# Full-height bias products, regrouped key products, expert products in pairs, and a new order of stages in a three-layer tower

### Which function is being tuned?

```python
# token layer: masked neighbour sum, MLP with layer norm
h = silu(layernorm(concat(atom[x], (mask * dist) @ neigh[x] * w_rd) @ w1 + b1)) @ w2 + b2
# phase attention on n = layernorm(h); all sums over tokens are causal
content, values, key_ph = n @ mc_w + mc_b, n @ ve_w + ve_b, tanh(n @ cpe_w + cpe_b) * pi
ao      = gelu([n, pos] @ hop_w1) @ hop_w2          # 4 heads: phases ("center") and a width
gate    = sigmoid(gelu(n @ sg_w1) @ sg_w2)
st_ph   = tanh(gelu([n, running_mean(n @ kce_w)] @ ksk_w1) @ ksk_w2) * pi
out1    = sum_k cos(q_ph - pos_k) * content_k, weighted over 5 offsets and 4 heads
out2    = sum_k cos(key_ph - st_ph_k) * gate_k * values_k / sqrt(running_sum(gate))
h = h + n + layernorm(out1 + out2) @ out_w + out_b
# 8 experts, the best 2 of each token, on m = layernorm(h)
y = sum over chosen e of gelu(m @ W1[e] + b1[e]) @ W2[e] + b2[e]
h = h + y
```

### Which lines change?

The bias products of `joint` use all 128 rows: the left operand is the first column of the identity, broadcast, and the right one the whole tile `vk_b`. In P1 the last two joints come ahead of the products for hop and gate. The first 10 products on `spin` of P1 become 14, four at its end go. The key transposes of group 0 (C0, first stage) move behind P1's third stage. Q1's first stage (weights: L1303 to L1307) and second stage (angle base: L1314) move between the chunks of C0. Group 1's key transposes and their copies move ahead of X0's second stage. On ScalarE the absolute value in Q1 comes one stage later, the arctangent comes after two of the eight scalings of L509, and of group 0's two copies of `xp1` the second comes a stage later. The first three expert products of group 0 run in the stretch that held products on `spin`, in banks 4, 5 and 3, and from the fifth on group 0's hidden blocks are made two at a time.

```diff
--- before.py
+++ after.py
@@ -80,8 +80,8 @@
        ("tie", P, E)]
 
 
-ORDER = ("T0 T0 T0 T0 T1 T1 T0 T0 T1 T0 T1 P0 P0 T1 P0 T1 Q0 P0 T1 W0 P0 Q0 P1 Q0 P1 Q0 C0 Q0 Q0 P1 Q0 Q0 P1 C0 "
-         "C0 P1 C0 P1 C0 Q1 C0 Q1 C0 Q1 C0 C0 X0 X0 Q1 X0 C1 Q1 Q1 X0 Q1 X0 X0 X0 X0 Q1 X0 C1 C1 X0 C1 X0 C1 "
+ORDER = ("T0 T0 T0 T0 T1 T1 T0 T0 T1 T0 T1 P0 P0 T1 P0 T1 Q0 P0 T1 W0 P0 Q0 P1 Q0 P1 Q0 Q0 Q0 P1 C0 Q0 Q0 P1 C0 "
+         "Q1 C0 P1 C0 Q1 P1 C0 C0 C0 Q1 C0 C0 X0 C1 X0 Q1 X0 Q1 Q1 X0 Q1 X0 X0 X0 X0 Q1 X0 C1 C1 X0 C1 X0 C1 "
          "X0 C1 X0 C1 X0 C1 X0 C1 X0 X1 X0 X0 X1 X0 X0 X1 X0 X0 X1 X0 X0 X1 X1 X1 X1 X1 X0 X1 X1 X1 X1 X1 X1 "
          "X1 X1 X1 X1 X1 X1 X1 X1 X1 X1").split()
 
@@ -266,6 +266,7 @@
             hid_mm hid_set y_base b2_hi b2_lo y_mm y_copied yt_mm y_set""".split()
         S = {n: sem(n) for n in names}
         hid_bank = (0, 1, 3)
+        first_bank = (4, 5, 3)
         ksk_bank = (2, 6)
         x_bank = (0, 4)
         turn_bank = (6, 4)
@@ -297,6 +298,9 @@
 
         def pair(t, c):
             return t[:, c, :, :].rearrange("p f d -> p (f d)")
+
+        def hid_rows(at):
+            return bank[first_bank[at] if at < 3 else hid_bank[at % 3]][:, :]
 
         def flat(t):
             return t.rearrange("p a b -> p (a b)")
@@ -488,13 +492,19 @@
                 act.wait_ge(S["w_pre"], g + 1)
                 nc.scalar.activation(wexp[:], wexp[:], ACT.Exp).then_inc(S["w_exp"], 1)
                 yield
-                act.wait_ge(S["kq_tanh"], g + 1)
-                act.wait_ge(S["st_tanh"], g + 1)
-                if g:
-                    act.wait_ge(S["k_feat"], 2 * g)
-                nc.scalar.activation(kph_abs[:], kph[:, g], ACT.Abs).then_inc(S["kph_abs_set"], 1)
-                yield
-
+                def magnitudes():
+                    act.wait_ge(S["kq_tanh"], g + 1)
+                    act.wait_ge(S["st_tanh"], g + 1)
+                    if g:
+                        act.wait_ge(S["k_feat"], 2 * g)
+                    nc.scalar.activation(kph_abs[:], kph[:, g], ACT.Abs).then_inc(S["kph_abs_set"], 1)
+
+                if g == 0:
+                    magnitudes()
+                yield
+
+                if g:
+                    magnitudes()
                 act.wait_ge(S["kph_abs_set"], g + 1)
                 for k in range(2):
                     for n, src, bias, scale in ((3, kph[:, g, k], None, TWO_PI / 2), (2, kph_abs[:, k], half_pi, -TWO_PI / 2)):
@@ -505,11 +515,14 @@
                 if g:
                     act.wait_ge(S["k_feat"], 2 * g + 1)
                     act.wait_ge(S["gcr_set"], 2)
-                    for t in range(8):
+                    for t in range(2):
+                        nc.scalar.mul(feat[:, g, 0, t, D:P], feat[:, g, 0, t, D:P], gcr[:, g, t:t + 1])
+                act.wait_ge(S["at_arg"], g + 1)
+                nc.scalar.activation(wscr[:, 3], wscr[:, 2], ACT.Arctan).then_inc(S["at_set"], 1)
+                if g:
+                    for t in range(2, 8):
                         ins = nc.scalar.mul(feat[:, g, 0, t, D:P], feat[:, g, 0, t, D:P], gcr[:, g, t:t + 1])
                     ins.then_inc(S["stored_q"], 1)
-                act.wait_ge(S["at_arg"], g + 1)
-                nc.scalar.activation(wscr[:, 3], wscr[:, 2], ACT.Arctan).then_inc(S["at_set"], 1)
                 yield
                 for k in range(2):
                     act.wait_ge(S["th_sum"], 2 * g + k + 1)
@@ -581,8 +594,11 @@
                 for k in range(2):
                     act.wait_ge(S["xp1_mm"], 2 * g + k + 1)
                     nc.scalar.copy(xp1[g][:, 512 * k:512 * k + 512], bank[x_bank[g] + k][:, :]).then_inc(S["xp1_set"], 1)
-                yield
-                yield
+                    if g == 0 and k == 0:
+                        yield
+                yield
+                if g:
+                    yield
                 for k in range(2):
                     act.wait_ge(S["xp2_mm"], 2 * g + k + 1)
                     nc.scalar.copy(xp2[g][:, 512 * k:512 * k + 512], bank[x_bank[g] + k][:, :]).then_inc(S["xp2_set"], 1)
@@ -605,7 +621,7 @@
                         act.wait_ge(S["hid_mm"], at + 1)
                         if at >= HB:
                             act.wait_ge(S["y_mm"], (at - HB) // 2 + 1)
-                        nc.scalar.activation(hid[:, at % HB], bank[hid_bank[at % 3]][:, :], ACT.Gelu).then_inc(S["hid_set"], 1)
+                        nc.scalar.activation(hid[:, at % HB], hid_rows(at), ACT.Gelu).then_inc(S["hid_set"], 1)
                     if n == 18 and g == 0:
                         copy_y(1)
                     yield
@@ -719,7 +735,7 @@
                 pe.wait_ge(late_in, 16)
                 if g:
                     pe.wait_ge(S["center_set"], 1)
-                    spin_products(10, 2)
+                    spin_products(14, 2)
                 pe.wait_ge(S["x_set"], g + 1)
                 if g:
                     spin_products(2, 2)
@@ -732,7 +748,7 @@
 
                 def joint(c, i):
                     if g:
-                        nc.tensor.matmul(bank[i][:, 0:VK], ones[0:1, 0:P], K["vk_b"][0:1, :], start=True, stop=False)
+                        nc.tensor.matmul(bank[i][:, 0:VK], ident[:, 0:1].broadcast_to([P, P]), K["vk_b"], start=True, stop=False)
                         pe.wait_ge(S["xt_set"], 2)
                     nc.tensor.matmul(bank[i][:, 0:VK], x_t[:, c * P:(c + 1) * P], K["vk_bd"], start=(g == 0),
                                      stop=True).then_inc(S["vk_mm"], 1)
@@ -764,9 +780,9 @@
                 joint(0, 3)
                 joint(1, 0)
                 if g:
+                    last_joints()
+                    yield
                     hop_and_gate()
-                    last_joints()
-                    yield
                     pe.wait_ge(S["h1_norm"], NG)
                     storage()
                     pe.wait_ge(S["h_mean_set"], NG)
@@ -780,7 +796,6 @@
                     pe.wait_ge(S["cos_set"], 1)
                     spin_products(3, 7)
                     pe.wait_ge(S["cos_set"], 2)
-                    spin_products(4, 7)
                 yield
                 pe.wait_ge(S["hop_set"], g + 1)
                 for c in range(NC):
@@ -865,6 +880,8 @@
                     at = g * NC + c
                     pe.wait_ge(S["qtr_set"], 2 * g + c // 2 + 1)
                     pe.wait_ge(S["ktr_set"], 2 * g + 2)
+                    if g:
+                        pe.wait_ge(S["hid_set"], 2)
                     if c:
                         pe.wait_ge(S["s_masked"], 2 * at - 1)
                     lo, hi = slice(0, D), slice(D, P)
@@ -975,16 +992,25 @@
                         mm = nc.tensor.transpose(bank[i + n][:, t * P:(t + 1) * P], f32[:, 4 * n + t, 0:2 * D], ident)
                     mm.then_inc(S["xp1_mm"], 1)
                 yield
-                if g == 0:
-                    spin_products(3, 2)
+                def first_product(n):
+                    nc.tensor.matmul(hid_rows(n), w1hi[:, n * HID:(n + 1) * HID], xp1[0][:, 0:512], start=True, stop=False)
+
+                if g == 0:
+                    pe.wait_ge(S["w1_hi"], 2)
+                    pe.wait_ge(S["ktr_set"], 4)
                     pe.wait_ge(S["at_arg"], 2)
                     spin_products(6, 2)
+                    pe.wait_ge(S["xp1_set"], 1)
+                    first_product(0)
+                    first_product(1)
                     pe.wait_ge(S["phi_set"], 2)
                     spin_products(5, 2)
                     pe.wait_ge(S["th_sum"], 4)
                     spin_products(6, 2)
                     pe.wait_ge(S["th_set"], 4)
                     spin_products(6, 2)
+                    pe.wait_ge(S["score_read"], 1)
+                    first_product(2)
                     pe.wait_ge(S["first_best"], 1)
                     spin_products(7, 2)
                 yield
@@ -1005,13 +1031,14 @@
                     k, e = n // E, n % E
                     if n == 0:
                         pe.wait_ge(S["xp2_set"], 2 * g + 1)
-                    if n == E or (n == 1 and g == 0):
+                    if n == E or (n == 4 and g == 0):
                         pe.wait_ge(S["xp2_set"], 2 * g + 2)
                     if n >= 3 or g:
                         pe.wait_ge(S["hid_set"], 16 * g + n - 2)
-                    o = bank[hid_bank[(16 * g + n) % 3]][:, :]
+                    o = hid_rows(16 * g + n)
                     toks = slice(k * 512, (k + 1) * 512)
-                    nc.tensor.matmul(o, w1hi[:, e * HID:(e + 1) * HID], xp1[g][:, toks], start=True, stop=False)
+                    if g or n >= 3:
+                        nc.tensor.matmul(o, w1hi[:, e * HID:(e + 1) * HID], xp1[g][:, toks], start=True, stop=False)
                     nc.tensor.matmul(o, w1lo[:, e * HID:(e + 1) * HID], xp2[g][:, toks], start=False,
                                      stop=True).then_inc(S["hid_mm"], 1)
 
@@ -1054,8 +1081,11 @@
                 else:
```

(7 more changed lines are left out.)

### Where does the old version spend its time?

How to read it: one execution, slowest core, us unless ns; L and a number is a source line. 1 busy time by engine, 2 the same in 40 slices (tenths; PEclk the granted TensorE clock), 3 DMA queues, 4 the chain that set the end, 5 groups by cost and what they waited for, 6 DMA issues and landing times.

```text
span 164.5 us, 2374 instructions
## 1 busy us (share of the span) xinstructions
PE 151.8 (92%) x810; PEld 85.7 (52%) x816; DVE 113.7 (69%) x339; ACT 83.6 (51%) x149; POOL 8.9 (5%) x38
## 2 busy tenths in 40 slices
PE   5899999989997999999998797999999999899991
PEld 1383465328773425447887345464675554563530
DVE  6999979977798982998679887894433798041202
ACT  3001151479298713994357548976314366645621
POOL 5301300140000000000000000000000000000000
PEclk9999999999999559999999999999999999999998
DMA  4999950300000000000000000000000000002011
GB/s 123 333 421 429 421 225 6 128 0 0 0 0 4 2 0 0 0 2 0 4 0 0 0 4 0 0 0 2 4 0 0 0 4 0 0 0 63 2 32 32
DMA packets 3779, 9.21 MB, mean 56 GB/s; under 512 B 2356, under 2 KB 2484, under 8 KB 3256
## 3 DMA queue, kind: packets, MB, share of 16 engines
q1 hardware_dynamic: 3768, 9.08, 14.8%
HBM read 8.55 MB, written 0.52 MB: 55 GB/s over the span
## 4 chain that ended last, share of the span: by engine, by line
PE 62%; DVE 28%; issue 5%; ACT 3%; POOL 0%; DVEq 0%; POOLq 0%
PE bank L1030 9%; PE bank L1014 6%; PE bank L624 5%; PE bank L1015 4%; PE bank L737 4%; PE bank L680 3%; DVE dist_sb L1155 2%; PE bank L658 2%; DVE invpos L1105 2%; PE bank L735 2%; PE bank L871 2%; PE bank L745 2%; PE bank L742 2%; DVE rs_v L1101 2%; PE bank L637 1%
## 5 line engine op out<-in xcount | busy, mean ns | idle before, releaser
L624 PE MATMUL bank<-spin 128*128 128x512 bf16 x120 | 30.0, 394 | 3.5 <-POOL spin L340 2.0
L608 ACT ACTIVATE hid<-bank 128x512 f32<-128x512 f32 x32 | 17.8, 602 | 19.3 <-PE bank L1015 19.3
L624 PEld LDWEIGHTS bank<-spin 128*128 128x128 bf16 x126 | 12.1, 101 | 18.3 <-issue 4.1
L1030 PE MATMUL bank<-hid,ffn_sb 128*64 128x512 f32 x64 | 16.4, 612 | 0.0
L1014 PE MATMUL bank<-xp,w1hi 128*128 128x512 f32 x32 | 14.6, 457 | 0.4 <-ACT xp L588 0.4
L1507 DVE TENSOR_TENSOR h<-bank,h 128x256 f32<-128x256 f32 (+1 forms) x5 | 1.8, 368 | 18.2 <-PE bank L1041 12.3
L1015 PE MATMUL bank<-xp,w1lo 128*128 128x512 f32 x32 | 12.6, 395 | 0.0
L1401 DVE TENSOR_TENSOR dist_sb<-bank,fold_sb 128x256 f32<-128x256 f32 x16 | 6.0, 419 | 7.9 <-PE bank L876 7.3
L1014 PEld LDWEIGHTS bank<-xp,w1hi 128*128 128x128 f32 x32 | 6.0, 188 | 7.5 <-ACT hid L608 3.8
L1155 DVE TENSOR_TENSOR dist_sb<-dist_sb,mask_in 128x1024 f32<-128x1024 f32 x8 | 9.2, 1218 | 0.0
L680 PE MATMUL bank<-dist_sb,neigh 128*64 128x512 f32 x32 | 9.0, 679 | 0.0
(11 more groups left out here) (275 smaller groups left out, 310.6 us busy)
## 6 DMA issues: line engine op xcount, KB each, us to landing
dist_sb<-in_dist SPq DMA_DIRECT2D x4, 1024.0 KB, 11.5
mask_in<-in_mask SPq DMA_DIRECT2D x2, 512.0 KB, 8.3
fold_sb<-in_folded SPq DMA_DIRECT2D x1, 998.0 KB, 11.3
ffn_sb<-in_ffn SPq DMA_DIRECT2D x1, 816.0 KB, 17.4
late_sb<-in_late SPq DMA_DIRECT2D x1, 728.5 KB, 16.0
mask_in<-in_mrows SPq DMA_DIRECT2D x1, 512.0 KB, 3.3
out<-h SPq DMA_DIRECT2D x8, 64.0 KB, 1.7
early_sb<-in_early SPq DMA_DIRECT2D x1, 167.0 KB, 2.3
```

Source lines behind the costliest of these rows:

```text
L608: nc.scalar.activation(hid[:, at % HB], bank[hid_bank[at % 3]][:, :], ACT.Gelu).then_inc(S["hid_set"], 1)
L624: nc.tensor.matmul(bank[i][:, :], spin[:, 0:P], spin[:, :], start=True, stop=True)
L1030: mm = nc.tensor.matmul(bank[2][j * D:(j + 1) * D, :], K["e_w2"][:, (e + j) * D:(e + j + 1) * D], hid[:, (at + j) % HB], start=False, stop ...
```

### What were the times without the change?

| what | value |
|---|---|
| median of three runs | 165.93 us (165.22 to 165.97) |
| the profiled execution: its own time, its span | 166.21 us, 164.5 us |
| TensorE busy | 151.8 us (92%), 810 matmul records |
| TensorE weight loads | 85.7 us (52%) |
| VectorE busy | 113.7 us (69%) |
| ScalarE busy | 83.6 us (51%) |
| products on `spin` (L624) | 30.0 us, 120 records |
| mean granted TensorE clock | 0.976 |

### What did the forecast say?

The prediction counted four stretches of the path to the end, with TensorE never idle in the experts: 3.0 + 1.3 + 1.1 + 1.2 = 6.6 us, so 165.9 - 6.6 = 159.3 us, between 157.3 and 162.0.

### What happened to the run time?

New time over old: 0.969, so faster.

| | kernel before | changed kernel |
|---|---|---|
| median of the first comparison | 165.57 us (163.83 to 165.97, 4 executions) | 160.03 us (159.85 to 160.67, 4 executions) |
| ratio, 95% interval | | 0.969 [0.962, 0.977] |
| the profiled execution: its own time, its span | 166.21 us, 164.5 us | 159.95 us, 158.2 us |
| all executions of this study | 39: 16 from 162.21 to 163.85 us, 23 from 165.16 to 166.22 us | 8: 7 from 159.85 to 161.56 us, one of 162.93 us |

The ratios in this document leave out executions that lie over 1.5% above the fastest of their kernel; where that hides the effect, all times are given.

The account below looks back on a forecast made before the run.

Parts of the forecast that it names:

- The one-row products halve the clock; full height keeps it up: In P1, full-height bias products were expected to keep the clock up; the whole arctangent wait of about 3.0 us goes.
- The last joints no longer stand behind hop and gate: In P1, the arctangent then comes once VectorE has made its argument; part of the same 3.0 us.
- 1.3 us from Q1's stages between the chunks: Chunks of group 0: angle base and weights fill VectorE's short waits for TensorE; 1.3 of some 2.5 us moved.
- 1.1 us from ScalarE's queue: Q1: VectorE waits 1.35 us for ScalarE's rounding; with key copies and one other out of the way, 1.1 us go.
- 1.2 us in the experts: Experts: six pairs save 1.1 us, three first products of 0.23 us leave; against new Gelu waits, 1.2 us in all.

### Why was the prediction right in size and partly wrong in cause?

Forecast was 159.3 us, a gain of 6.6 us, as the sum of 3.0 (the clock in P1), 1.3 (Q1's two stages between the chunks), 1.1 (ScalarE's queue in Q1) and 1.2 (experts). Measured was 160.03 us against 165.57 us, a gain of 5.5 us, and 6.3 us between the two profiled spans.

P1 stands for the projections of group 1, C0 for the attention chunks of group 0, Q1 for the phases of group 1, and `x` of group 1 is the tile that P1 starts from.

**The main cause.** In the first comparison about 3.0 of the 5.5 us are one fall of TensorE's granted clock in P1, which three of the four executions of the kernel before have by their times, and 2.2 us are shorter waits in three later stretches. These are measured cleanly: two traces in which the clock does not fall behind 17 us, the kernel before with only four more products on `spin` (161.8 us) and the changed kernel (159.4 us), differ by 2.4 us: 0.75 in the chunks, 1.17 in Q1, 0.33 in the experts, and 0.2 ahead of `x`, which the change does not touch. The fall is seen in the stretch from `x` of group 1 to the last query sums: 23.47 us in the profile of the kernel before, with a granted clock of 0.5 for about 7 us, and 20.4 us in both traces without the fall, so 3.0 us for one fall. Of 39 executions of the kernel before, 23 took over 165 us and 16 below 164 us; of 8 of the changed kernel one stood out, with 162.93 us. The mean of the 39 is 164.67 us and that of the 8 is 160.77 us, a gain of 3.9 us. In it the falls are worth an estimated 1.5 us (23 of 39 times the 2.6 us between the means of the two groups), and the shorter waits are the larger part. What is left between the two profiled spans, 0.98 us ahead of `x`, lies where the change does nothing, and is no gain: the second trace of the changed kernel took 50.65 us there, no less than the kernel before with 50.49 us.

**"The one-row products halve the clock; full height keeps it up": the step that failed.** Its 3.0 us are the size of one fall, but that the forecast came near the measured time is in part luck: it charged the fall in full, since the profile it was read from had one, and so had three of the four executions it was compared with. And the cause is not one product. With full-height bias products alone the kernel took 165.24 us, no less than before (165.22 us), and in its trace the clock fell in P1 and in two later places. With four more products on `spin` alone, and one-row products, nine of ten executions were below 164 us. With both, in the old order, all four took 165.2 to 166.1 us: in the trace P1 was at full clock, TensorE was busy for only 2.73 of the 4 us behind it, and the clock fell there, for a price of 2.8 us. In the new order going back to one-row products gave 162.2 to 163.7 us in ten executions (median 162.82 us), where the changed kernel took 159.9 to 161.6 us in seven of eight, and its trace has the clock at 0.50 from 57 to 64 us; 10 instead of 14 products on `spin` changed nothing that can be seen. So the clock hangs on more than one kind of product: in the changed order full height is needed, and is worth 2.4 us; in the old order it did not help (12 of 14 executions with it took over 164.1 us), and there more filling products helped, with one-row products behind them. The change has both full height and the new order, and with both a fall that costs time was seen in one of eight executions. Which part of the new order it takes, and what the four products on `spin` removed from the end of P1 do, was not tested. Why a given execution falls and another of the same kernel does not stays open in these runs.

The Trainium skill, page "TensorE: Matmul & The Clock Gate", section "Part 1: The HAM clock gate", says that the clock is set to 1.2 or 2.4 GHz by recent activity, seen in windows that do not start with the kernel, so that the same kernel varies from run to run. That agrees with the rows at 0.50 and 1.00 and with 39 executions in groups near 162.3, 163.6 and 165 to 166 us; by itself it does not show that this is the reason for the groups.

**"The last joints no longer stand behind hop and gate": no gain that the runs show.** (The joints are the products of P1 that give content, values and key phases.) Without a fall VectorE reads the arctangent 11.44 us after `x` in the old order and in the new one; with the fall the kernel before needed 14.49 us. With one-row products in the changed kernel it was 11.44 us in spite of a fall, but that fall began 7.0 us after `x` instead of 3.8 us, so this does not show that the new place shields the read. The price of that fall came later, 2.2 us, behind 25 products on `spin` that TensorE had to work through in a row.

**"1.3 us from Q1's stages between the chunks": right mechanism, too large.** The forecast was that Q1's weights and angle base fill VectorE's short waits between the chunks of group 0. The gain is 0.75 us, and with the two stages alone put back the trace lost exactly that. About 2.5 us of VectorE's work left its old place, but behind it VectorE now waits 0.88 us for TensorE's variance products: the next limit was near.

**"1.1 us from ScalarE's queue": right.** In Q1 VectorE's rounding waited for ScalarE behind copies of keys and of `xp1`. The stretch from the variance to the expert mask is 1.17 us shorter, and with the key transposes and key copies of group 1 alone put back it was 1.05 us longer again. So nearly all comes from these copies, which now stand before those of the experts. The 0.1 us that is left is shared by the later copy of `xp1` and the other moves on ScalarE, none of which was undone alone.

**"1.2 us in the experts": too large.** Counted were 1.1 us for six pairs of hidden blocks, and three first products moved out of the stage. The gain is 0.33 us. A second hidden block does save 0.19 us (0.24 against 0.43 us), but making the blocks one at a time again cost only 0.42 to 0.45 us, because TensorE, being ahead, waits 0.48 us for a copy of y and 0.22 us for Gelu. The three early products, 0.7 us of work at 0.23 us each, are mostly paid back at the start of the stage. First, the third of them and the seven filling products behind it hold up the transposes that need the mask: from the mask's addition to these transposes it is 1.43 us (101.85 to 103.28 us), against 1.07 us before (107.79 to 108.86 us):

```profile
101.53 0.23 PE bank L996
101.75 1.53 PE bank L640 x7
103.28 0.87 PE bank L1021 x8
```

This is the changed kernel's chain of waits; its last mask operation starts at 102.11 us and takes 0.20 us, and the transposes start at 103.28 us, behind seven products nobody reads. In the kernel before the same place of the chain is:

```profile
108.86 0.87 PE bank L995 x8
```

Second, TensorE waits for Gelu at the first hidden block of which it makes both products here, which it did not do before:

```profile
105.72 0.50 PE L1041 MATMUL bank<-xp,w1hi 128*128 128x512 f32 x1 [0.22 <-ACT hid L624]
```

The early products were not undone alone; this part of the account is read from the traces.

### What carries over to other kernels?

When one profile shows a fall of the clock, look at the times and clocks of all executions first: a fall that comes in 23 of 39 is worth its share and not its full price, and its cure has to be judged by how many executions still have it. Look behind the gap that is filled: here, with the gap ahead of P1 filled and full-height products, the fall came behind P1 instead. Count filling products as work in TensorE's queue: they stood about 1 us before real products that were ready here, and more after a fall. When an engine's work is moved out of a full stretch, look for the next engine that is nearly late before counting all of it.

### What did the runs show of the hardware that was not expected?

The granted clock of one and the same kernel differs between executions: its mean was 0.975 to 0.979 at 162.2 to 162.5 us, 0.996 to 0.998 at 163.3 to 163.9 us, and 0.953 to 0.976 or 0.99 at 165.2 to 166.2 us. A lower mean can go with a shorter time, in the changed kernel too: 159.85 to 160.12 us at 0.978, 160.67 to 161.56 us at 1.000. In the changed kernel's first profile the records show 0.5 from 9 to 16 us; in the profile of the kernel before they show 1.00 there, yet the same early pair of products took 1.7 times as long, first in the kernel before, then in the changed one:

```profile
5.63 1.09 PE L637 MATMUL bank<-thn 4*100 4x512 bf16 x2 [0.48 <-DVE thn L1109]
5.62 0.63 PE L653 MATMUL bank<-thn 4*100 4x512 bf16 x2 [0.48 <-DVE thn L1139]
```

The changed kernel's second profile, with a recorded 1.00 throughout, has 1.09 us as well, and reaches `x` of group 1 1.1 us later than its first. So early in a span the time of a product says more of the clock than the record does.
